# Graph attention with transposed outputs, eight segments in one sequence, and the softmax division on GpSimd

## What was changed

- The product of probabilities and features is turned round: the features are the stationary operand (128 x 64), the probabilities the moving one (512 columns). The two heads of a pair write the lower and upper 64 partitions of one PSUM bank. The four contraction steps of a pair are spread over the tiles of the next pair.
- The softmax division is taken from the pair's output and put on every tile: VectorE makes a 128 x 1 reciprocal, GpSimd multiplies the 128 x 512 tile by it, ahead of the transpose.
- Elu is two VectorE passes. Layer 0 needs no transposing any more; layer 1 is transposed back (`back`) before it is added to `x`.
- The two halves become one sequence of eight segments; later masks, and the statistics of three graphs, are made inside the tile loop.
- The attention vectors are made by matmuls from transposed weights. Loads are spread out, and the query latents are made two heads at a time.

```diff
@@ gat_step
-        NE = 5
+        NE = 6
-        probs_t = sb("g_probs_t", [P, NS, NT, P])
+        probs_t = sb("g_probs_t", [P, 2, 2, NT, N])
-        SEGMENTS = [(0, 0), (0, 1), (1, 0), (1, 1)]
+        SEGMENTS = [(0, 0), (0, 1), (1, 0), (1, 1), (0, 2), (0, 3), (1, 2), (1, 3)]
-        LAG = NT
-        DIVIDE, LOW_EXP, ELU = 13, 14, 15
+        MASK_AT = (None, 12, 98, 130)
+        LAG, INVERSE = NT + 1, 2
+        CHUNKS, BACK = (9, 11, 13, 15), 22
+        LOW_EXP, ELU = 19, 21
+        STEPS = TILES + BACK + LAG + 1
...
@@ gpsimd
-            for p in range(B // 2):
-                for step in range(PAIRS):
-                    pool.wait_ge(divided, p * PAIRS + step + 1 + 2)
-                    butterflies.step(pool, 2 * p + step // butterflies.STEPS, step % butterflies.STEPS)
+            for i in range(TILES):
+                pool.wait_ge(rsum_ready, i + 1)
+                pool.tensor_scalar(expo[:, i % NE, :], expo[:, i % NE, :], rsums[:, i % 8:i % 8 + 1], None, ALU.mult
+                                   ).then_inc(probs_ready, 1)
+                if i % PT == PT - 1:
+                    pair = i // PT
+                    butterflies.step(pool, pair // butterflies.STEPS, pair % butterflies.STEPS)
...
@@ tensor
+            def turn(i):
+                out = begin(use_of["tile", i])
+                pe.wait_ge(probs_ready, i + 1)
+                for c in range(NT):
+                    last = pe.transpose(out[:, c * P:(c + 1) * P], expo[:, i % NE, c * P:(c + 1) * P], ident[:, :])
+                last.then_inc(turned, 1)
+
+            def attend(pair, k):
+                segment, q = pair // GP, pair % GP
+                if k == 0:
+                    pe.wait_ge(turn_free, freed("tile", pair * PT + PT - 1))
+                    if pair >= 2:
+                        pe.wait_ge(elu_ready, pair - 1)
+                for a in range(2):
+                    h = 2 * q + a
+                    last = pe.matmul(out_ps[pair % 2][a * GO:(a + 1) * GO, :],
+                                     feat[:, segment % 2, k, h * GO:(h + 1) * GO], probs_t[:, pair % 2, a, k, :],
+                                     start=(k == 0), stop=(k == NT - 1))
+                if k == NT - 1:
+                    last.then_inc(attn_done, 1)
+
+            def back(pair):
+                out = begin(use_of["back", pair])
+                pe.wait_ge(elu_ready, pair + 1)
+                for t in range(NT):
+                    last = pe.transpose(out[:, t * P:(t + 1) * P], head_out[:, pair % 2, t * P:(t + 1) * P],
+                                        ident[:, :])
+                last.then_inc(turned, 1)
...
@@ vector
+            def inverse(i):
+                dve.wait_ge(exp_done, i + 1)
+                dve.reciprocal(rsums[:, i % 8:i % 8 + 1], sums[:, i % 8:i % 8 + 1]).then_inc(rsum_ready, 1)
+
+            def elu(pair):
+                layer, graph = SEGMENTS[pair // GP]
+                target = hidden_t[:, graph % 2, pair % GP, :] if layer == 0 else head_out[:, pair % 2, :]
+                dve.wait_ge(low_exp, pair + 1)
+                dve.tensor_scalar(low[:, :], low[:, :], 1.0, -1.0, ALU.min, ALU.add).then_inc(low_ready, 1)
+                dve.wait_ge(low_ready, pair + 1)
+                dve.tensor_tensor(target, out_ps[pair % 2][:, :], low[:, :], ALU.max).then_inc(elu_ready, 1)
+
+            for t in range(NT):
+                statistics(t)
+            variances(0, first)
+            vector_copy(0)
+            inverse_roots(0, first)
+            for step, t in mask_of(0):
+                step(t)
+            self_copy(0)
+            for i in range(STEPS + LAG):
+                if 0 <= i - INVERSE < TILES:
+                    inverse(i - INVERSE)
+                if i < NT:
+                    feature_copy(0, i)
+                elif 0 <= i - LAG < STEPS:
+                    if i - LAG < TILES:
                         tile_copy(i - LAG)
...
+                if 2 <= i < 8:
+                    statistics(2 * i)
+                    statistics(2 * i + 1)
...
+                for graph in range(1, B):
+                    if 0 <= i - MASK_AT[graph] < len(masks[graph]):
+                        step, t = masks[graph][i - MASK_AT[graph]]
                         step(t)
+                if (i - ELU) % PT == 0 and 0 <= (i - ELU) // PT < PAIRS:
+                    elu((i - ELU) // PT)
```

More of the change, by code:

```diff
@@ L148, in extras, with freed @@
             found = []
[L150 to L155, removed]
+            if i == 5:
+                found.append(("vector", 1))
+            pair = (i - BACK) // PT
+            if (i - BACK) % PT == 0 and 0 <= pair < PAIRS and SEGMENTS[pair // GP][0] == 1:
+                found.append(("back", pair))
+            if step == 6 and i < TILES:
+                found.append(("latent", segment))
             if segment + 1 < len(SEGMENTS):
[L157 to L160, removed]
-            return found
[L164 to L173, removed]
+                if step == 14:
+                    found.append(("self", segment + 1))
+                if step in (17, 20, 23, 26):
+                    found.append(("feature", segment + 1, (step - 17) // 3))
+            return found
+        order = [("vector", 0), ("self", 0)] + [("feature", 0, t) for t in range(NT)]
+        for i in range(STEPS):
+            order += ([("tile", i)] if i < TILES else []) + extras(i)
+        use_of = {use: u for u, use in enumerate(order)}
+        def freed(*use):
+            return use_of[use] + 1
+        butterflies = DownButterflies(sem, d["down_t"], d["down_turned"], room, sb)
         block = ctx.enter_context(nc.Block())
@@ L177, in _, with load_x @@
         def _(sp):
[L178 to L183, removed]
[L185 to L189 removed]
+            def load_x(b):
+                sp.dma_start(x_res[:, b * NT:(b + 1) * NT, :], d["x"][b].rearrange("(t p) c -> p t c", p=P)
+                             ).then_inc(x_loaded[b], 16)
@@ new lines, in _ @@
+            load_context(2)
+            sp.wait_ge(turned, use_of["vector", 1] + 1)
+            butterflies.load(sp, 0)
+            load_context(3)
+            for n in range(LATENTS):
+                store_latent(n)
+                if n + 1 < LATENTS:
+                    load_latent(n + 1)
+                if n % 2 and n // 2 + 1 < B:
+                    butterflies.store(sp, n // 2)
+                    butterflies.load(sp, n // 2 + 1)
+            butterflies.store(sp, B - 1)
+            for n in range(2):
+                sp.wait_ge(q_stored[n], 16 * (LATENTS // 2))
@@ L199, in _ @@
         @block.tensor
         def _(pe):
-            pe.sem_inc(attn_done, NS)
-            pe.wait_ge(ident_ready, 16)
[L203 to L263, removed]
-                        for c in range(KC):
-                            last = pe.matmul(turn_ps[u % 2][:, i * XR:(i + 1) * XR], kcq_t[:, c, n * QH // 4 + i, :],
-                                             wqr[:, c, n * QH // 4 + i, :], start=(c == 0), stop=(c == KC - 1))
-                    last.then_inc(turned, 1)
-                def turn_pair(segment, q):
-                    pair = segment * GP + q
-                    turn(use_of("pair", segment, q), [head_out[:, pair % 2, t, :] for t in range(NT)],
-                         (elu_ready, p * PAIRS + pair + 1))
-                def attend(i):
-                    segment, pair, h, t = i // SEG, i // (2 * NT), i // NT % GH, i % NT
-                    pe.wait_ge(turn_free, p * USES + use_of("tile", segment, i % SEG) + 1 + 2)
-                    if i % (2 * NT) == 0:
-                        pe.wait_ge(divided, p * PAIRS + pair + 1)
-                    at = (t * 2 + h % 2) * GO
-                    for k in range(NT):
-                        last = pe.matmul(out_ps[pair % 2][:, at:at + GO], probs_t[:, i % NS, k, :],
-                                         feat[:, segment % 2, k, h * GO:(h + 1) * GO],
-                                         start=(k == 0), stop=(k == NT - 1))
-                    last.then_inc(attn_done, 1)
-                self_terms(0)
-                neighbour(0)
-                neighbour(1)
-                for t in range(NT):
-                    feature(0, t)
-                for i in range(TILES):
@@ new lines, in begin, with vector @@
+            def begin(u):
+                if u >= 2:
+                    pe.wait_ge(turn_free, u - 1)
+                return turn_ps[u % 2]
+            def vector(layer):
+                out = begin(use_of["vector", layer])
+                pe.wait_ge(v_loaded[layer], 16 * (2 - layer))
+                turned_w = (w0_turned, room)[layer]
+                for c in range((1, KD)[layer]):
+                    for k in range(KD):
+                        last = pe.matmul(out[:, c * 2 * GH:(c + 1) * 2 * GH], turned_w[:, k, c * P:(c + 1) * P],
+                                         a_blocks[:, k, layer, :], start=(k == 0), stop=(k == KD - 1))
+                last.then_inc(turned, 1)
```

(215 more changed lines are left out.)

287 lines of the change are left out of this document (88 added, 199 removed).

## The program it belongs to

```python
feat = jnp.einsum('nf,hfo->hno', x, W)
attn_self = jnp.einsum('hno,ho->hn', feat, a_self)
attn_neigh = jnp.einsum('hno,ho->hn', feat, a_neigh)
e = attn_self[:, :, None] + attn_neigh[:, None, :]
e = jax.nn.leaky_relu(e, LRELU_ALPHA)
e = e + MASK_VAL * (1.0 - adj)[None, :, :]
alpha = jax.nn.softmax(e, axis=-1)
out = jnp.einsum('hnm,hmo->hno', alpha, feat) + b[:, None, :]
out = jnp.transpose(out, (1, 0, 2)).reshape(out.shape[1], -1)
return jax.nn.elu(out)
```

## Where the time went without the edit

| | |
|---|---|
| profiled execution, its time | 2237.63 us |
| its span | 2235.8 us |
| mean granted TensorE clock | 0.944 |
| busy share: PE, PEld, DVE, ACT, POOL | 88%, 71%, 64%, 42%, 31% |
| first leaky relu of the first tile | 51.03 us |
| last tile copy of graph attention (start) | 585.79 us |
| first statistics pass of the next step (start) | 597.54 us |

### One profiled run, no edit

How to read it: one execution, slowest core, us unless ns; L and a number is a source line. 1 busy time by engine, 2 the same in 40 slices (tenths; PEclk the granted TensorE clock), 3 DMA queues, 4 the chain that set the end, 5 groups by cost and what they waited for, 6 DMA issues and landing times. The chain is left out here.

```text
span 2235.8 us, 28425 instructions
## 1 busy us (share of the span) xinstructions
PE 1958.4 (88%) x10420; PEld 1588.1 (71%) x10420; DVE 1427.1 (64%) x2811; ACT 943.8 (42%) x2002; POOL 694.2 (31%) x455
## 2 busy tenths in 40 slices
PE   1899979999544955999999999999768999999998
PEld 0888878888433524788888888888636777777776
DVE  6977789778886152777777778777664434343434
ACT  0766657767311021655555555555341122121221
POOL 0111111111243011655555555555311222222222
PEclk9998989999776985999999999999989999999999
DMA  7001020010330084434443444444100000000002
GB/s 273 1 1 39 1 88 8 1 39 2 123 145 38 0 324 136 112 106 125 112 131 101 128 112 113 123 126 110 67 16 14 29 22 22 29 15 29 28 1 76
DMA packets 69768, 165.84 MB, mean 74 GB/s; under 512 B 7296, under 2 KB 32512, under 8 KB 62208
## 3 DMA queue, kind: packets, MB, share of 16 engines
q1 hardware_dynamic: 64304, 147.52, 22.3%
q10 hardware_dynamic: 5328, 16.52, 2.0%
HBM read 92.18 MB, written 21.50 MB: 51 GB/s over the span
## 5 line engine op out<-in xcount | busy, mean ns | idle before, releaser
L1128 POOL TENSOR_SCALAR x_expo<-x_expo,x_rsums 128x512 f32<-128x512 f32 x256 | 399.6, 1570 | 312.8 <-DVE x_rsums L1306 312.0
L284 PE MATMUL g_out_ps<-g_feat,g_probs_t 128*128 128x64 f32 x2048 | 265.6, 275 | 0.0
L1232 ACT ACTIVATE x_expo<-x_score_ps,x_neg_max 128x512 f32<-128x512 f32 x256 | 176.4, 689 | 208.0 <-DVE x_neg_max L1301 207.9
L284 PEld LDWEIGHTS g_out_ps<-g_feat,g_probs_t 128*128 128x128 f32 x2048 | 258.6, 198 | 0.0
L349 ACT ACTIVATE g_expo<-g_expo,g_neg_max 128x512 f32<-128x512 f32 x256 | 184.1, 719 | 146.0 <-DVE g_neg_max L500 141.7
L1678 DVE SCALAR_TENSOR_TENSOR f_z<-f_up_ps,f_scale_now,f_silu 128x512 f32<-128x512 f32 x64 | 48.0, 750 | 302.7 <-PE f_up_ps L1527 294.4
L1476 POOL TENSOR_TENSOR f_z_low<-f_z,f_z_high 128x512 fp32r<-128x512 f32 x64 | 83.2, 1300 | 455.6 <-ACT f_z_high L1603 455.6
L1325 DVE TENSOR_TENSOR x_probs_low<-x_turn_ps,x_probs_high 128x512 fp32r<-128x512 f32 x256 | 176.6, 690 | 68.6 <-ACT x_probs_high L1257 68.0
L1301 DVE TENSOR_REDUCE x_neg_max<-x_score_ps 128x1 f32<-128x512 f32 x256 | 169.9, 685 | 44.9 <-PE x_score_ps L1141 43.8
L1191 PE MATMUL x_out_ps<-x_o_now,x_latent_high 128*128 128x512 f32 x512 | 191.9, 415 | 4.5 <-DVE x_res L1339 2.3
L443 DVE COPY g_probs_t<-g_turn_ps 128x512 f32<-128x512 f32 x256 | 175.8, 687 | 28.1 <-ACT g_relu_ps L343 14.6
(11 more groups left out here) (193 smaller groups left out, 4150.6 us busy)
## 6 DMA issues: line engine op xcount, KB each, us to landing
x_o_now<-o_split SPq DMA_DIRECT2D x32, 1024.0 KB, 5.1
x_k_stack<-x_k_made SPq DMA_DIRECT2D x128, 256.0 KB, 4.7
x_q_stack<-x_q_made SPq DMA_DIRECT2D x128, 128.0 KB, 2.3
o_split<-x_o_made SPq DMA_DIRECT2D x8, 1024.0 KB, 14.4
f_raw<-in_up_gate SPq DMA_DIRECT2D x16, 512.0 KB, 3.7
x_res<-in_x SPq DMA_DIRECT2D x4, 1024.0 KB, 7.5
ffn_w<-in_ffn_w SPq DMA_DIRECT2D x1, 4096.0 KB, 19.3
g_a_rows<-in_down_t SPq DMA_DIRECT2D x4, 1024.0 KB, 6.6
```

What stands on the lines that cost most here:

```text
L284: last = pe.matmul(out_ps[pair % 2][:, at:at + GO], probs_t[:, i % NS, k, :], feat[:, segment % 2, k, h * GO:(h + 1) * GO], start=(k == 0) ...
L1128: pool.tensor_scalar(expo[:, n % NE, :], expo[:, n % NE, :], rsums[:, n % 8:n % 8 + 1], None, ALU.mult).then_inc(probs_ready, 1)
L1232: act.activation(expo[:, n % NE, :], score_ps[n % 2][:, :], ACT.Exp, bias=neg_max[:, n % 8:n % 8 + 1], accum_out=sums[:, n % 8:n % 8 + 1]) ...
```

## Expected

VectorE, with its waits for GpSimd, was taken to bound the tile loop: 525 us instead of 535, 10 us won. With 24 us won at the start and 5 us lost at the end, 29 us: 2206 us, range 2165 to 2243.

## Measured

Change in run time: +0.6%.

The changed kernel takes 2251.45 us (median; 2249.35 to 2252.94) beside 2233.76 us for the kernel before: ratio 1.006, 95% interval 1.0036 to 1.0085. (The two medians by themselves lie 0.8% apart, which is inside the interval.)

What follows compares the result with a forecast made beforehand.

Steps and rivals of the forecast that it cites:

- the 2.05 us a tile for the loop (525 us): Graph attention's tile loop: about 2.05 us for each of 256 tiles, 525 us instead of 535, so 10 us won.
- VectorE's 1.88 us: Tile loop: VectorE's copy and reduction 1.37 us, reciprocal about 0.16, masks, features and elu about 0.35 us a tile.
- 0.18 us for its waits for GpSimd: Tile loop: some 68 VectorE mask and first elu passes, delayed 0.7 us each beside GpSimd, add about 0.18 us a tile.
- GpSimd was forecast at 1.86 us a tile: Tile loop: GpSimd's 1.57 us a tile plus a butterfly of 2.36 us every eight tiles, 1.86 us in all.
- its halves overlap: Output product on TensorE: 0.46 us a tile if the array halves overlap, 0.91 us if they run one after the other.
- 24 forecast: Start of the attention: without ten products and reductions and twelve statistics, first relu near 27 us, 24 us won.
- The end, forecast 5 us longer: End of the attention: a longer chain of division, turn, four product steps and back transpose loses 5 us.
- The strongest way to the other side: Tile loop: halves one after the other and GpSimd waits give 2.25 us a tile, 576 us, about 2257 us; slower 0.13.

## Afterwards

### Why the prediction was wrong

The forecast was 2206 us, faster; the kernel came out at 2251.45 us, slower by 0.6%.

**The main cause is the softmax division on GpSimd in every tile's chain.** With the division left out and all else as changed, the kernel took 2218.43 us where the one before took 2239.25 us: ratio 0.9907 instead of 1.006, 34 us, more than the change lost. The division takes 1.54 us a tile and a butterfly step 2.37 us every eight tiles, 1.84 us a tile back to back. In stretches without other work the loop before ran at 1.59 us a tile; the changed one runs at 1.82 us, GpSimd's rate, busy 28.71 of 29.00 us. Two further runs place it. With the same products on a scratch tile that nobody waits for, 22.9 of the division's 31.4 us of loop time were won; with the division kept and the butterflies left out, the quiet stretches fell to 1.63 us a tile, and 24.9 us of loop and 22 us of the kernel's time were won. The run without the division does no division at all, while the kernel before spent 22.1 us of VectorE on it; what it would cost in another place of the changed kernel no run shows.

**The step that failed is the 2.05 us a tile for the loop (525 us).** The prediction took one sum for each engine over the whole loop, the largest (VectorE's 1.88 us) as the pace, and added 0.18 us for its waits for GpSimd. Measured: 572.5 us from first to last tile, 2.24 us each. The sums were not too small: GpSimd was forecast at 1.86 us a tile and VectorE, waits included, at 2.05, and over the loop GpSimd was busy for 1.82, TensorE for 1.80 and VectorE for 1.74. No engine sets the pace of the whole loop, because the stretches have different limits: GpSimd in quiet ones (1.82 us), TensorE in those with feature products (2.65 us; 39.50 of 42.50 us busy), VectorE and ScalarE where masks are made (2.59 us). The loop's time is the sum over stretches, each at its own slowest, and what an engine has free in one stretch isn't saved for the next: GpSimd idled 12 of 42.5 us in a feature stretch, and the quiet stretch behind it ran at GpSimd's 1.82 us again. That the six tile buffers are too few to work ahead is read from the program; their number was not raised in any run. The kernel before had the same feature stretches (2.77 us) and ran the quiet ones faster.

**What TensorE gained was mostly gained where it didn't set the pace.** The output product fell from 265.6 to 153.5 us, its halves overlap (0.27 us a record instead of 0.46 us), as the prediction allowed for. A feature stretch still won only 0.12 us a tile (2.77 to 2.65). The Trainium skill, TensorEngine Tiling (Array Packing), section Theoretical Speedup, gives up to two times for a dimension of 64 or less; here it is 1.7 times a record.

**ScalarE's order was missed.** The prediction has no term for ScalarE. The elu's exponential stands in ScalarE's queue 19 steps after its pair begins, and the pair's output product, spread over the next pair's tiles, isn't ready: 93.5 us of waiting, 2.9 us a pair, with the next leaky relus behind it. With the elu two steps later that wait was 9.3 us and the profiled loop 17.9 us shorter (ratio 1.0024). With the division out as well the ratio was 0.980: 58.3 us less loop, more than the sum of both.

**The waits of VectorE for GpSimd were the right mechanism, sized too high.** The prediction put 0.18 us a tile, 46 us, on passes that read and write SBUF only. The first elu pass rose from a mean of 421 ns without the division to 614 ns, the mask passes' median from 420 ns in the kernel before to 819 ns for one kind, and single passes took up to 2.56 us. Against undisturbed passes of the same kinds that is about 22 us in all, half of the forecast. With GpSimd working and nobody waiting for it, the loop was 8.5 us longer than with GpSimd's division gone. The Trainium skill, SBUF — State Buffer, section Who interferes with whom, calls this an exclusive lock between the two engines, held for the whole instruction; the trace agrees, as 35 of the 40 mask and elu passes that took over 0.62 us in the changed kernel ended 0.28 us after a GpSimd instruction did.

**The work moved into the loop came back as tile time.** The first tile came 30 us earlier (24 forecast), and the 24.2 us between the last tile of the first half and the first of the second went. But segment 0, the first 32 tiles, took 2.55 us a tile instead of 1.83, 23 us more: there stand twelve statistics passes, 7.0 us of TensorE for the second attention vector at once, and a GpSimd that stood 11.9 us for the first butterfly's load. Without the masks of graphs 1 to 3 the loop was 37.3 us shorter, more than without the division; but those masks have to be made in both kernels, and about 23 us of the 37.3 are their work (an estimate from their passes in the kernel before). Against the loop before without its break (502.9 us) the changed loop is about 70 us longer: 31.4 us go with the division, and most of the rest lies where masks and statistics now stand. What remains open is the exact share of each of these, as the pieces of segment 0 weren't run one by one. The end, forecast 5 us longer for its longer chain, came out 1.8 us shorter.

**The strongest way to the other side hit the number, but mostly by luck**: it named 2.25 us a tile, and 2.24 us was measured. It counted on halves of the array running one after the other, which they don't, and on VectorE's waits for GpSimd piling up, which came to half of what was forecast; the time went to the division's rate, ScalarE's order and the masks instead.

### What to carry to other kernels

When work moves to an idle engine, compare that engine's time for one tile with the pace of the fastest stretch, not with the average: 1.84 us on GpSimd fits under a mean of 2.06 us and still slowed the stretches that ran at 1.59 us, and at 1.55 us a tile, without the butterflies, it hardly did (1.63 us). Read the pace stretch by stretch before summing, and see how many tiles an engine can run ahead. When a product is spread over later steps, move what reads it in an in-order queue by as many steps; a wait like ScalarE's 93.5 us stands in the profile's list of waits.

### What the runs showed that was not expected

- VectorE passes with SBUF operands only can wait longer than one division: a mask pass took 1.78 us instead of 0.42 us beside a butterfly of 2.35 us even with the division left out, as the butterfly holds GpSimd longer.
- Ahead of a step of the output product on the array's halves the weight load stands 0.17 to 0.33 us after the transposes', with no waiting that the profile shows: 22.9 us between 30 and 580 us under "issue". The matmuls themselves show no idle time there (0.0 in the line of L307), so nothing shows that it cost time. The Trainium skill, TensorEngine Tiling (Array Packing), section Key Properties, says that a change of tiling mode drains TensorE; no run here separates that from other causes.
- Leaving out the division and moving the elu together gave more (58.3 us of loop) than the sum of each alone (49.3 us).
- TensorE's mean granted clock over the loop was 0.89 (0.94 before), with TensorE less busy (80% instead of 93%). A feature stretch, where TensorE sets the pace, went with it: 42.4 us at a mean of 0.92 in the changed kernel, 41.2 at 0.95 without the division, 39.9 at 1.00 without the later masks (1.00 is the upper of its two levels, 2.4 GHz; less is a mix of both). So part of what those runs won in feature stretches may be the clock; no run separates it.
